# Gated cross-attention with a low-rank linear layer: padded factor loads, another order of the factors, gates spread by TensorE, W in four blocks

**Trace summary.** The page is one execution under the profiler, slowest core; times in us unless marked ns, Lnnn a source line. Parts: engine busy times, 40 slices in busy tenths (PEclk is TensorE's granted clock), DMA queues, the critical chain, the costliest instruction groups (busy, mean ns, idle before and its releaser), DMA issues.

```text
span 301.4 us, 6510 instructions
## 1 busy us (share of the span) xinstructions
PE 295.1 (98%) x2072; PEld 282.5 (94%) x2072; DVE 229.9 (76%) x798; ACT 183.8 (61%) x540; POOL 225.3 (75%) x275
## 2 busy tenths in 40 slices
PE   7999999999999999999999999999999999999994
PEld 5899999999999999999999999999999999999994
DVE  3787778885887778788497778778877887787775
ACT  2775666564775666566475666566666665676662
POOL 4477877785687877777578877787778777877855
PEclk9999999999999999999999999999999999999999
DMA  7863655442786494455265578544445565444013
GB/s 199 338 193 140 244 211 210 171 166 86 257 270 205 169 251 180 164 210 211 91 184 195 210 245 291 203 150 157 172 169 211 210 209 189 156 155 167 38 70 139
DMA packets 16894, 56.39 MB, mean 187 GB/s; under 512 B 2134, under 2 KB 2406, under 8 KB 16861
## 3 DMA queue, kind: packets, MB, share of 16 engines
q1 hardware_dynamic: 16425, 55.19, 53.1%
q10 hardware_dynamic: 436, 0.80, 0.8%
HBM read 35.84 MB, written 16.78 MB: 175 GB/s over the span
## 4 chain that ended last, share of the span: by engine, by line
PE 93%; DMA 2%; POOL 1%; DVE 1%; ACT 1%; issue 0%; DVEq 0%; ACTq 0%; POOLq 0%
PE y_ps L637 67%; PE a_ps L696 10%; PE y_ps L705 10%; PE y_ps L676 2%; PE c_ps L627 2%; DMA low_out_sb<-in_low_out 2%; PE a_ps L644 1%; PE y_ps L648 1%; POOL x_bias L404 0%; PE y_ps L782 0%; POOL rs L415 0%; PE y_ps L786 0%; POOL x_bias L425 0%; PE y_ps L778 0%; PE c_ps L618 0%
## 5 line engine op out<-in xcount | busy, mean ns | idle before, releaser
L637 PE MATMUL y_ps<-wc,xT 128*128 128x256 f32 x1512 | 223.2, 301 | 0.0
L637 PEld LDWEIGHTS y_ps<-wc,xT 128*128 128x128 f32 x1512 | 209.4, 189 | 2.0
L404 POOL TENSOR_TENSOR x_bias<-x,bias_g 128x512 f32<-128x512 f32 x63 | 81.5, 1294 | 55.7 <-DVE x L878 55.7
L390 POOL TENSOR_TENSOR xT<-xt_raw,xT 128x512 fp32r<-128x512 f32 x64 | 83.3, 1303 | 0.1
L511 ACT ACTIVATE expd<-y_ps,neg_max,rs 128x77 f32<-128x77 f32 x63 | 26.4, 418 | 78.9 <-DVE neg_max L864 78.9
L415 POOL TENSOR_TENSOR rs<-stat_eps,half_neg 128x2 f32<-128x2 f32 (+1 forms) x66 | 45.7, 692 | 5.2
L922 DVE SCALAR_TENSOR_TENSOR o_sb<-y_ps,rs,x_bias 128x512 f32<-128x512 f32 x63 | 46.8, 744 | 0.3
L525 ACT ACTIVATE squares<-x,x_nmean 128x512 f32<-128x512 f32 x64 | 45.5, 711 | 1.9 <-DVE x_nmean L886 1.9
L705 PEld LDWEIGHTS y_ps<-stacks,pT 110*128 110x128 f32 x254 | 39.2, 190 | 5.4
L853 DVE BATCH_NORM_STATS2 bn<-x_sb 128x6 f32<-128x512 f32 x64 | 43.8, 684 | 0.0
L878 DVE SCALAR_TENSOR_TENSOR x<-a_ps,x_sb 128x512 f32<-128x512 f32 x63 | 42.7, 678 | 0.5 <-PE a_ps L696 0.5
(11 more groups left out here) (95 smaller groups left out, 193.1 us busy)
## 6 DMA issues: line engine op xcount, KB each, us to landing
x_sb<-in_x SPq DMA_DIRECT2D x32, 512.0 KB, 4.3
xt_raw<-in_xt SPq DMA_DIRECT2D x31, 512.0 KB, 5.2
out<-o_sb SPq DMA_DIRECT2D x31, 512.0 KB, 3.0
stacks<-v_hi SPq DMA_DIRECT2D x2, 308.0 KB
w_all<-in_w SPq DMA_DIRECT2D x2, 256.0 KB, 6.6
stacks<-v_hi SPq DMA_DIRECT2D x2, 252.0 KB
stacks<-v_lo SPq DMA_DIRECT2D x2, 252.0 KB
stacks<-v_hi SPq DMA_DIRECT2D x2, 192.0 KB
```

The source lines that it names most:

```text
L390: pool.tensor_tensor(xT[:, k % TRING, 1, :, :], xt_raw[:, k % XRING // UNIT, k % UNIT, :, :], xT[:, k % TRING, 0, :, :].bitcast(F32), ALU. ...
L404: pool.tensor_tensor(x1_bias[:, q, :], x1[:, j, :], bias_g[:, :], ALU.add).then_inc(x1b_ready, 1)
L637: mm = pe.matmul(y_half(k, h)[:, 0:n], xT[:, k % TRING, part, c, :], wc[:, c, w, h * H:h * H + n], start=(c == 0 and part == 0 and w == 0) ...
```

**Starting point.**

- time, median of 3: 303.68 us (303.41 to 306.55)
- profiled execution, its own time: 303.24 us
- its span: 301.4 us
- PE busy: 295.1 us (98%)
- DVE busy: 229.9 us (76%)
- POOL busy: 225.3 us (75%)
- ACT busy: 183.8 us (61%)
- granted TensorE clock: 1.0 of full speed throughout

**Task.**

```python
def xattn(h, ctx):
    p = softmax(einsum('bsd,bvd->bsv', h, ctx))
    return einsum('bsv,bvd->bsd', p, ctx)

def ffn(h, W, b, lora_down, lora_up, down_aux, up_aux):
    lilora = up_aux @ (lora_up @ (lora_down @ down_aux))
    return h @ W.T + b + h @ lilora.T

x = x + tanh(g_xattn) * xattn(layernorm(x), ctx)
x = x + tanh(g_ffn) * ffn(layernorm(x), W, b, ...)
```

**Modification.** Six things are changed, all in the part that runs before the first tile. The factor arrays are padded with zero rows to multiples of 16 (100 to 112 and 50 to 64), and the first context load reads 80 rows instead of 77. The second factor's product (`up`) comes first, and the first factor's (`dn`) follows in two halves of 256 columns, each with its own cut. The two gates are an array of their own, loaded into one partition and spread to 128 by a product with a row of ones; tanh now runs ahead of the factors' copies. W lies in memory as four contiguous blocks. The load of the first transposed rows of `x` moves from ScalarE's queue to SyncE's, behind W's block 0, and W's block 3 moves to ScalarE's queue. GpSimd instead of ScalarE copies the context's high columns into `wc`; the low ones have a semaphore of their own, which the first scores await later. On TensorE the transposes of W's block 2 move behind the low-rank product of block 1.

```diff
@@ -148,6 +151,14 @@
 
             return y_ps[0:LR, 0, 0, :]
 
+        def dn_bank(h):
+
+            return a_ps[0:LR, 0:H] if h == 0 else y_ps[0:LR, 0, 1, 0:H]
+
+        def gates_ps():
+
+            return y_ps[:, 2, 1, 0:2]
+
         def w_bank(c):
 
             return y_ps[:, 1 + c // 2, c % 2, :]
...
@@ -194,7 +207,7 @@
 
         def columns_done(n):
 
-            return 2 * n + 2 + (2 if n >= 2 else 0)
+            return 2 * n + 1 + (2 if n >= 2 else 0)
 
         def real(t):
 
...
@@ -226,8 +239,7 @@
         block = stack.enter_context(nc.Block())
 
         def load_w(eng, c):
-            at, end = 2 + c * D if c else 0, 2 + (c + 1) * D
-            eng.dma_start(w_all[:, at:end], W[:, at:end]).then_inc(ld_w[c], 16)
+            eng.dma_start(w_all[:, 2 + c * D:2 + (c + 1) * D], W[c]).then_inc(ld_w[c], 16)
 
         @block.sync
         def _(sp):
...
@@ -319,9 +331,10 @@
                              xt_in[0, :, n * D:n * D + D]).then_inc(done, 16)
 
             sp.dma_start(low_in_sb[:, :], low_in).then_inc(ld_in, 16)
+            sp.dma_start(gate_row[:, :], gates).then_inc(ld_gates, 16)
             load_w(sp, 0)
+            sp.dma_start(xt_raw[:, 0, 0, :, :].rearrange("p c r -> p (c r)"), xt_in[0, :, 0:D]).then_inc(ld_first_xt, 16)
             load_w(sp, 2)
-            load_w(sp, 3)
             load_x(0, 0)
             load_x0t(1, ld_xt[0])
             load_xt(1, 1)
...
@@ -435,6 +448,8 @@
 
             xt_landed(pool, 0, 0)
             pool.tensor_copy(xT[:, 0, 0, :, :], xt_raw[:, 0, 0, :, :]).then_inc(x0_hi, 1)
+            pool.wait_ge(ct_hi_ok, 1)
+            pool.tensor_copy(wc[:, :, 0, D:D + V], ct_part(0, 0)[:, :, 1:VP].bitcast(F32)).then_inc(c_cols, 1)
             for k in (-2, -1):
                 step(k, k)
             pool.wait_ge(ld_b, 16)
...
@@ -445,10 +460,10 @@
 
         @block.scalar
         def _(act):
-            act.dma_start(c_rows[1:VP, :], ctx_in[0]).then_inc(ld_ctx, 16)
+            act.dma_start(c_rows[1:1 + V_UP, :], ctx_in.rearrange("b v d -> (b v) d")[0:V_UP, :]).then_inc(ld_ctx, 16)
             act.dma_start(low_out_sb[:, :], low_out).then_inc(ld_out, 16)
             load_w(act, 1)
-            act.dma_start(xt_raw[:, 0, 0, :, :].rearrange("p c r -> p (c r)"), xt_in[0, :, 0:D]).then_inc(ld_first_xt, 16)
+            load_w(act, 3)
 
             def ctx_rows_hi(n):
 
...
@@ -575,17 +590,16 @@
                 variance(T - 2, T - 2)
                 variance(T - 1, T - 1)
 
-            act.wait_ge(low_mm, 1)
-            act.activation(dn_st[:, :], a_ps[0:LR, :], ACT.Copy).then_inc(dn_hi_ok, 1)
-            act.wait_ge(low_mm, 2)
-            act.activation(up_st[:, :], up_bank(), ACT.Copy).then_inc(up_hi_ok, 1)
-            prep(0, TURN)
-            act.wait_ge(ct_hi_ok, 1)
-            act.activation(wc[:, :, 0, D:D + V], ct_part(0, 0)[:, :, 1:VP].bitcast(F32), ACT.Copy).then_inc(c_cols, 1)
-            act.wait_ge(ld_w[0], 16)
-            act.activation(tg[:, :], w_all[:, 0:2], ACT.Tanh).then_inc(tg_ok, 1)
+            act.wait_ge(gates_mm, 1)
+            act.activation(tg[:, :], gates_ps(), ACT.Tanh).then_inc(tg_ok, 1)
             act.wait_ge(tg_ok, 1)
             act.activation(tg_row[:, :], tg[:, 0:1], ACT.Copy).then_inc(row_gate, 1)
+            act.wait_ge(low_mm, 1)
+            act.activation(up_st[:, :], up_bank(), ACT.Copy).then_inc(up_hi_ok, 1)
+            for h in range(2):
+                act.wait_ge(low_mm, 2 + h)
+                act.activation(dn_st[:, h * H:(h + 1) * H], dn_bank(h), ACT.Copy).then_inc(dn_hi_ok, 1)
+            prep(0, TURN)
 
             for c in range(KC):
                 act.wait_ge(w_tr, c + 1)
...
@@ -604,10 +618,17 @@
                     pe.matmul(y_ps[:, 0, 1, 0:P], ident[:, :], ident[:, :], start=True, stop=True)
 
             pe.wait_ge(ident_ok, 4)
-            stay_busy(8)
+            stay_busy(7)
+            pe.wait_ge(ld_gates, 16)
+            pe.wait_ge(ones_ok, 1)
+            pe.matmul(gates_ps(), ones_row[:, :], gate_row[:, :], start=True, stop=True).then_inc(gates_mm, 1)
+            pe.wait_ge(ld_out, 16)
+            pe.matmul(up_bank(), low_out_sb[:, 0:LR], low_out_sb[:, LR:LR + D], start=True, stop=True)\
+                .then_inc(low_mm, 1)
             pe.wait_ge(ld_in, 16)
-            pe.matmul(a_ps[0:LR, :], low_in_sb[:, 0:LR], low_in_sb[:, LR:LR + D], start=True, stop=True)\
-                .then_inc(low_mm, 1)
+            for h in range(2):
+                pe.matmul(dn_bank(h), low_in_sb[:, 0:LR], low_in_sb[:, LR + h * H:LR + (h + 1) * H], start=True, stop=True)\
+                    .then_inc(low_mm, 1)
             def prep(n, k):
                 if k == TURN:
 
...
@@ -651,13 +672,14 @@
             def first_scores():
 
                 pe.wait_ge(x0_hi, 1)
-                pe.wait_ge(c_cols, 2)
-                pe.wait_ge(ct_lo_ok, 1)
+                pe.wait_ge(c_cols, 1)
                 for c in range(KC):
                     pe.wait_ge(w_hi_ok, c + 1)
                     score_part(c, 0, 0)
                     cw_part(c, 0, 0)
+                    pe.wait_ge(ct_lo_ok, 1)
                     cw_part(c, 1, 0)
+                pe.wait_ge(c_cols_lo, 1)
                 for c in range(KC):
                     pe.wait_ge(w_lo_ok, c + 1)
                     score_part(c, 0, 1)
...
@@ -782,18 +804,17 @@
                 pe.matmul(w_bank(c), dn_st[:, c * P:(c + 1) * P], up_st[:, :], start=False, stop=True,
                           skip_group_check=True).then_inc(w_tr, 1)
 
-            pe.wait_ge(ld_out, 16)
-            pe.matmul(up_bank(), low_out_sb[:, 0:LR], low_out_sb[:, LR:LR + D], start=True, stop=True)\
-                .then_inc(low_mm, 1)
             prep(0, TURN)
             w_transposes(0)
-            w_transposes(2)
             pe.wait_ge(dn_ok, 1)
             pe.wait_ge(up_ok, 1)
             low_rank(0)
             w_transposes(1)
             low_rank(1)
+            w_transposes(2)
+            pe.wait_ge(dn_ok, 2)
             low_rank(2)
+            pe.wait_ge(tg_ok, 1)
             w_transposes(3)
             low_rank(3)
             all_tiles(step, prep, T - 3)
...
@@ -801,6 +822,7 @@
 
         @block.vector
         def _(dve):
+            dve.memset(ones_row[:, :], 1.0).then_inc(ones_ok, 1)
             dve.memset(expd[:, :, :], 0.0).then_inc(expd_ok, 1)
 
             def ctx_rows_lo(n):
...
@@ -982,15 +1004,17 @@
             ctx_mean(0)
             prep(0, CENTRE)
 
-            dve.wait_ge(dn_hi_ok, 1)
-            dve.tensor_tensor(dn_st[2 * LQ:LR, :], a_ps[2 * LQ:LR, :], dn_st[2 * LQ:LR, :].bitcast(F32), ALU.subtract)\
-                .then_inc(dn_ok, 1)
             dve.wait_ge(up_hi_ok, 1)
             dve.tensor_tensor(up_st[LQ:2 * LQ, :], up_bank()[LQ:2 * LQ, :], up_st[LQ:2 * LQ, :].bitcast(F32),
                               ALU.subtract).then_inc(up_ok, 1)
+            for h in range(2):
+                cols = slice(h * H, (h + 1) * H)
+                dve.wait_ge(dn_hi_ok, h + 1)
+                dve.tensor_tensor(dn_st[2 * LQ:LR, cols], dn_bank(h)[2 * LQ:LR, :], dn_st[2 * LQ:LR, cols].bitcast(F32),
+                                  ALU.subtract).then_inc(dn_ok, 1)
             prep(0, TURN)
             dve.tensor_tensor(wc[:, :, 1, D:D + V], ct_ps(0)[:, :, 1:VP], ct_part(0, 0)[:, :, 1:VP].bitcast(F32), ALU.subtract)\
-                .then_inc(c_cols, 1)
+                .then_inc(c_cols_lo, 1)
             dve.wait_ge(row_gate, 1)
             dve.memset(tg_row[0:1, :], 1.0).then_inc(row_gate_ok, 1)
 
...
@@ -1023,15 +1047,20 @@
     xt = np.reshape(x, (b * n // (UNIT * 128), 128, UNIT, d // 128, 128))
     xt = np.reshape(np.transpose(xt, (0, 4, 2, 3, 1)), (b * n // (UNIT * 128), 128, UNIT * d))
 
-    gates = np.broadcast_to(np.concatenate([g_xattn, g_ffn]), (128, 2))
+    def padded(a):
+
+        rows = -(-a.shape[0] // 16) * 16
+        return np.concatenate([a, np.zeros((rows - a.shape[0], a.shape[1]), a.dtype)])
+
+    gates = np.reshape(np.concatenate([g_xattn, g_ffn]), (1, 2))
     rows = np.reshape(L0_ffn_W, (d // 128, 128, d // 128, 128))
-    rows = np.reshape(np.transpose(rows, (1, 2, 0, 3)), (128, d * d // 128))
+    rows = np.reshape(np.transpose(rows, (2, 1, 0, 3)), (d // 128, 128, d))
 
     ins = {
-        "x": x, "xt": xt, "ctx": ctx_1024, "w": np.concatenate([gates, rows], axis=1),
+        "x": x, "xt": xt, "ctx": ctx_1024, "w": rows, "gates": gates,
         "b": L0_ffn_b,
-        "low_in": np.concatenate([thrice(np.transpose(L0_ffn_lora_down)), L0_ffn_down_aux], axis=1),
-        "low_out": np.concatenate([thrice(L0_ffn_lora_up), np.transpose(L0_ffn_up_aux)], axis=1),
+        "low_in": padded(np.concatenate([thrice(np.transpose(L0_ffn_lora_down)), L0_ffn_down_aux], axis=1)),
+        "low_out": padded(np.concatenate([thrice(L0_ffn_lora_up), np.transpose(L0_ffn_up_aux)], axis=1)),
     }
     arrays, args = {}, []
     for name, a in ins.items():
```

(7 more changed lines are left out.)

**Estimate beforehand.** A chain of latencies was taken to bound the kernel up to the first score product, TensorE afterwards. That product moving from 11.14 to near 10.2 us was to gain 0.9 us, giving 302.8 us, range 302.1 to 303.8.

**Outcome.** The kernel now needs 0.56% more time.

The changed kernel takes 305.96 us (median of 22 executions, 302.8 to 307.46), the kernel before, beside it, 303.59. The ratio on record, taken over the fast runs, is 1.0056 (95% interval 1.0039 to 1.0073); that of the two medians is 1.0078, because a median falls into the larger of two groups. The forecast was 302.8 us with a range up to 303.8.

A forecast was written before the change was run, and what follows sets the result against it.

The forecast's parts named there:

- TensorE as the limit afterwards, so that the change acts in the head alone: After the first score product TensorE is busy 275.79 of 275.91 us, so only an earlier 11.14 us start can pay.
- The head as a chain of latencies, with each product's length taken from the trace before: Before the first score product, waits in sequence set the time; the factors' product keeps its earlier length, 1.09 us.
- The second factor's landing near 5.2 us: In the head, the factors' load was to land near 5.2 us instead of 6.58, its product starting then.
- the forecast's uneven spread over the DMA engines: Loads of 50 and 100 partitions in the head spread unevenly over the DMA engines; removing them was to bring the earlier landing.
- The copies and low parts as they were, and 0.4 us for the halves: Steps stay 1.09, 0.60 and 0.69 us, the halves add about 0.4 on VectorE; first low-rank product near 7.9 to 8.1.
- Three groups of chunk transposes and about 2.2 us to the first score product: From first low-rank product to first score product: three chunk transposes instead of two, about 2.2 us against 1.96, ending near 10.2.
- The first rows of x and GpSimd's copy ending in time: Moved to the other queue, x lands earlier; its cast and GpSimd's column copy, about 0.4 us, end by the first score product.
- The way to the other side that was named, W's fourth block landing late in ScalarE's queue: If that queue stays slow, the block's transposes and product end past 11.1 us; head grows 0.5, 304.2 in all; slower by over 1%: 0.02.

**Why the prediction was wrong.**

The main cause of the measured 305.96 us is TensorE's clock at the start. Executions of both kernels fall into short and long ones, cut at 304.8 us: 24 of 33 of the changed kernel are long and 3 of 59 of the kernel before, with medians about 2.6 us apart. In the one long execution of the changed kernel that was traced, TensorE ran the factor products and the first transposes of W at 1.2 GHz instead of 2.4. The second factor's product took 1.97 us instead of 1.09, and the first tile's score products ended at 18.11 us instead of 16.12. The trace's entry of a granted clock of full speed starts at 11.18 us there, at 5.27 in a short execution of the same kernel.

What the engine did at the start differs. Before, it ran eight idle products (products of the identity matrix, which keep it busy until the first load lands) to 5.3 us and went straight on to a factor's product (from 5.24); the clock rose at 5.16. Now it runs seven to 4.9, then the small product that spreads the gates, and then waits for the second factor: until 5.83 in one short execution and 5.98 in a long one, and not at all in another short one. With ten idle products in place of seven, which fill that wait, only 2 of 10 executions were long. With eight it was 5 of 9, and the kernel before with seven had 2 of 10, but with five, which leave 0.73 us of wait, 4 of 4. So it is the wait, more than the one product left out, that makes the low rate frequent. These are small counts: the direction is clear, the shares are not exact. The order of the factors opens this wait: in the traced short execution the first factor had landed at 4.91 us, the second at 5.78. This is read from the landings; no run put the order back, and what the gates' product adds was not separated either. Nor do the runs show what decides a single execution: a short one (303.85 us) and the long one (305.41) ran the same work on TensorE at the same times, to 0.01 us, up to 5.4 us.

**TensorE as the limit afterwards, so that the change acts in the head alone: right.** In the traced short execution it was busy 275.67 of 275.80 us from 20 us on, in the traced long one 270.00 of 270.00 from 20 to 290. The long one's loss stands at its first score product already, which came at 13.51 us instead of 11.53.

**The head as a chain of latencies, with each product's length taken from the trace before: this is the step that failed, and it moved the median out of the range.** The forecast carried the second factor's product over at 1.09 us, and a price for the clock stood at nothing in its sum. These lengths hold at one level of the clock only. In the long execution every piece of the chain from 5.98 us to the first score product is TensorE's own work, at half the rate to about 11.2, so the copies and low parts on the other engines are no longer on the path. The page gave no warning: the clock column reads full speed from the first slice in short and long executions alike, and the page before says the same of a head in which TensorE ran at the lower level until 5.16 us. The warning was in the lengths. In the kernel before with three idle products taken away, two records of a 512-column product took 1.97 us under a clock column of 1.00. The Trainium skill, in "TensorE: Matmul & The Clock Gate", section "Seeing it yourself", warns that the recorded clock events have been seen to be unreliable; no run here shows that, as the recorded entries (5.27 and 11.18 us) fall where the products change their length, and only the column, which has no entry to go by before them, misleads. The Trainium skill, in "TensorE: Matmul & The Clock Gate", section "What's actually happening", has 1.2 GHz as the engine's default, which activity lifts. The traces agree: every one starts at the lower level, with idle products 0.21 us apart, where transposes of the same shape lie 0.11 apart after the rise.

**The second factor's landing near 5.2 us: too early.** It landed at 5.45 and 5.78 us in the two short traces, at 5.93 in a long one, at 5.90 with ten idle products and at 6.78 with eight. Without the padding it was 6.54 to 6.57 in three traces. Of the 0.8 us gained in the profiled execution, where 1.4 were forecast, 0.6 is a shorter load (145 KB padded in 4.59 us, 113 KB unpadded in 5.19) and 0.2 an earlier issue. The unpadded load's landing is recorded in 11 parts, one of them right after the issue, and the padded one's in 16. That fits the forecast's uneven spread over the DMA engines, but no run measured the padding alone.

**The copies and low parts as they were, and 0.4 us for the halves: right in the short execution.** They took 1.09, 0.60 and 0.68 us, then 0.43. But with the later landing the first low-rank product started at 8.75, not at 7.9 to 8.1: the gain was 0.43 us where 1.1 to 1.3 were forecast.

**Three groups of chunk transposes and about 2.2 us to the first score product: too short, in the short execution too.** By the start of the rows, which the forecast went by, it was 2.61 us (8.75 to 11.36); by the chain of waits it was 2.78. Before, the chain took 2.06 us, from 9.18 to the first score product's row:

```profile
11.24 0.32 PE y_ps L648
```

Of the 0.72 more, 0.44 is the third group of transposes, for which the forecast had put only 0.24 though four of them took 0.44 in the trace before as well. Another 0.26 is the wait for W's block 2, which now stands in the queue behind the first rows of `x`: its transposes took 0.66 us instead of 0.44, and 0.04 passed before them. So the 0.43 won at the factors is lost again. The first score product starts 0.29 us later on the chain (11.53 against 11.24), and its stage ends 0.11 later (16.12 against 16.01). That fits the 303.63 us of the short executions against 303.53. They lie within the range, but with none of the gain that was forecast.

**The first rows of x and GpSimd's copy ending in time: right.** They ended at 10.05, against 11.09 for the cast alone before. But that wait and the chain through W had ended almost together before (11.09 and 11.24), so that an earlier `x` could give little by itself, and it was paid for with the later block 2. In the two profiled executions the rows of `x` landed at 8.99 us instead of 10.42, and block 2 at 9.92 instead of 7.74. Both kernels' loads keep the DMA engines full meanwhile. The stretch from 9 to 11.3 us, before and then after (length, then the busy time of PE, PEld, DVE, ACT and POOL, the clock, the DMA share and GB/s):

```profile
9.00:11.30 2.30, 2.12 (x13) 1.71 (x14) 1.79 (x6) 2.03 (x6) 0.74 (x2) 1.00 1.03 403
```

```profile
9.00:11.30 2.30, 2.26 (x16) 1.81 (x16) 2.19 (x6) 1.77 (x3) 2.25 (x3) 1.00 1.04 412
```

What one load gained here by its place another lost. The Trainium skill, "DMA: Bandwidth & Descriptors", section "Issuing engines are not separate DMA queues", says that loads issued from different engines run on the same 16 DMA engines; the two shares, 1.03 and 1.04 with loads of both queues under way, are in keeping with it.

**The way to the other side that was named, W's fourth block landing late in ScalarE's queue, did not come about.** In the traced short executions nothing waited for this block (block 3); it was block 2 that came late, in the other queue.

**What to carry to other kernels.**

Where TensorE is kept awake by idle products until the first load, look at what stands between them and the first real product, with the spread of the load's landing (here 5.45 to 6.78 us). A wait there, with one small product in it, cost this kernel 2.6 us in most of its executions, against 0.43 us that the reordering gained at the factors. Idle products that filled the wait made the long executions few, but not none. Read the engine's rate at the start from the lengths of one kind of product, not from the clock column, and time enough executions to see two groups before a median is believed. And where the DMA engines are full, a load moved forward can move another back: look at which of them is awaited next.

**What the runs showed of the hardware.**

Once the rise was missed, it didn't come with the next few busy microseconds. In the kernel before with five idle products TensorE was busy without a gap from 4.81 us, and the clock rose at 14.35. With seven, in a long execution, it was busy without a gap from 1.58 us, idle products included, and the clock rose at 14.25. In the changed kernel, busy from 5.98, it rose at 11.18 in one execution, and with eight idle products, busy from 6.82, at 14.25. One and the same kernel went either way from one execution to the next: the changed kernel's clock rose at 5.27, 5.44 and 11.18 us in three traces, with the same work at the same times up to 4.9 us.
